# Turning the layer-normed tile by a DMA transpose, one tile later, in a two-layer graph kernel

### What does this kernel compute?

```python
# layer 0: of every row only the first 64 neighbours are kept
Ab = A > 0
keep = Ab & (jnp.cumsum(Ab.astype(jnp.int32), axis=1) <= 64)
cnt = keep.sum(axis=1, keepdims=True)
nb_mean = (keep @ X) / jnp.maximum(cnt, 1.0)
xj = leaky_relu(nb_mean @ W_nb.T + b_nb)
xi = leaky_relu(X @ W_line.T + b_line)
x = layernorm(x + xi + jnp.where(cnt > 0, xj, 0))
# layer 1: masked attention
Wh = h @ W + bW
e = leaky(Wh @ a1 + b1 [:, None] + (Wh @ a2 + b2)[None, :], 0.2)
e = jnp.where(adj > 0, e, -9e15)
x = layernorm(x + softmax(e, axis=1) @ Wh)
```

### What does the change do?

The eight TensorE transposes of a tile and ScalarE's copy of them are gone. SyncE issues one DMA transpose of `h_cut` into `hT` (`turn_h`), behind the mask transposes of the step. The product with the attention weights (`make_v`) of a tile is made one step later, behind the first quarter of the sums. ScalarE's cut of the product (`high_v`) now stands between its two halves of the mask flags, and VectorE's (`low_v`) behind the cut of h and ahead of the second `mask_places`.

```diff
--- before.py
+++ after.py
@@ -243,7 +243,7 @@
         leak_ready = sem("leak_ready")
         hh_ready, hl_ready = sem("hh_ready"), sem("hl_ready")
         hb_ready, hb_stored = sem("hb_ready"), [sem(f"hb_stored{i}") for i in range(2)]
-        h_transposed, hT_ready, v_done = sem("h_transposed"), sem("hT_ready"), sem("v_done")
+        h_turned, v_done = sem("h_turned"), sem("v_done")
         vh_ready, vl_ready, ab_ready = sem("vh_ready"), sem("vl_ready"), sem("ab_ready")
 
         shift_ready, mfirst_landed, b_spread, bpos_ready = sem("shift_ready"), sem("mfirst_landed"), sem("b_spread"), sem("bpos_ready")
@@ -773,6 +773,12 @@
 
                 for s in range(2):
                     sp.wait_ge(r_stored[s], 16 * (T // 2))
+                def turn_h(t):
+                    sp.wait_ge(hl_ready, t + 1)
+                    if t:
+                        sp.wait_ge(v_done, t)
+                    sp.dma_start_transpose(hT[:].rearrange("p h (k i) -> p (h k) i", i=P), h_cut[:].rearrange("p h d -> p (h d)")).then_inc(h_turned, 16)
+
                 for t in range(T):
                     load_r(t)
                     if t + 3 < T:
@@ -781,6 +787,8 @@
                     if t + 1 < T:
                         turn_keep(sp, t + 1, 0)
                         turn_keep(sp, t + 1, 1)
+                    if t:
+                        turn_h(t - 1)
                     if t + 3 < T:
                         sp.wait_ge(w_ready, 2 * (t + 2) + 2)
                         load_adj(sp, t + 3, 1)
@@ -795,6 +803,7 @@
                 sp.wait_ge(k_turned[1][1], 8 * T)
                 for k in range(CT):
                     sp.dma_start(m_first[:, k, :].bitcast(U16), m_dram[k]).then_inc(mfirst_landed, 16)
+                turn_h(T - 1)
                 for s in range(2):
                     sp.wait_ge(hb_stored[s], 16 * T // 2)
 
@@ -823,6 +832,10 @@
 
             @block.scalar
             def _(act):
+                def high_v(t):
+                    act.wait_ge(v_done, t + 1)
+                    nc.scalar.activation(halves(v_high, t), hw_v, ACT.Copy, scale=V_SCALE).then_inc(vh_ready, 1)
+
                 def step(t, u, prev=True, mask=True, nxt=True, main=True):
                     v = 1 - u
                     if prev:
@@ -844,10 +857,12 @@
                         nc.scalar.activation(xx[v][:, :], xx[v][:, :], ACT.Identity, scale=rstd[:, 0:1], bias=ln_offset).then_inc(h_ready, 1)
                         act.wait_ge(h_ready, t)
                         if not early(t, 2):
-                            act.wait_ge(h_transposed, t - 1)
+                            act.wait_ge(h_turned, 16 * (t - 1))
                         nc.scalar.activation(h_cut[:, 0, :], xx[v][:, :], ACT.Copy, scale=H_SCALE).then_inc(hh_ready, 1)
                     if mask:
                         mask_flags(act, t + 2, u, 0)
+                    if not early(t, 2):
+                        high_v(t - 2)
                     if is_step(t, T - 1):
                         act.wait_ge(shift_ready, 1)
                         for q in range(KNOWN // 4):
@@ -856,20 +871,22 @@
                                                  bias=b_shift).then_inc(bpos_ready, 1)
                     if mask:
                         mask_flags(act, t + 2, u, 1)
-                    if prev:
-                        act.wait_ge(h_transposed, t)
-                        if not early(t, 2):
-                            act.wait_ge(v_done, t - 1)
-                        nc.scalar.activation(hT[:].rearrange("p h d -> p (h d)"), bank[4][:, :].bitcast(F16), ACT.Copy).then_inc(hT_ready, 1)
-                    if prev:
-                        act.wait_ge(v_done, t)
-                        nc.scalar.activation(halves(v_high, t - 1), hw_v, ACT.Copy,
-                                             scale=V_SCALE).then_inc(vh_ready, 1)
+                    if is_step(t, T):
+                        high_v(T - 1)
 
                 run_steps(act, step)
 
             @block.vector
             def _(dve):
+                def low_v(t):
+                    dve.wait_ge(vh_ready, t + 1)
+                    nc.vector.scalar_tensor_tensor(out=halves(v_low, t), in0=hw_v,
+                                                   scalar=V_SCALE, in1=halves(v_high, t),
+                                                   op0=ALU.mult, op1=ALU.subtract).then_inc(vl_ready, 1)
+                    nc.vector.scalar_tensor_tensor(out=ab[:, :, bass.ds(t, 1)], in0=hw_ab.unsqueeze(2),
+                                                   scalar=sc[:, I_AB:I_AB + 1], in1=cab[:, 0:2].unsqueeze(2),
+                                                   op0=ALU.mult, op1=ALU.add).then_inc(ab_ready, 1)
+
                 def step(t, u, prev=True, mask=True, nxt=True, main=True):
                     v = 1 - u
                     if prev:
@@ -895,6 +912,8 @@
                         dve.wait_ge(hh_ready, t)
                         nc.vector.scalar_tensor_tensor(out=h_cut[:, 1, :], in0=xx[v][:, :], scalar=H_SCALE, in1=h_cut[:, 0, :],
                                                        op0=ALU.mult, op1=ALU.subtract).then_inc(hl_ready, 1)
+                    if not early(t, 2):
+                        low_v(t - 2)
                     if mask:
                         mask_places(dve, t + 2, u, 1)
                         mask_count(dve, t + 2, u)
@@ -907,14 +926,8 @@
                             nc.vector.tensor_tensor_reduce(out=junk_first[:, 0:KNOWN * P], in0=m_first[:, k, 0:KNOWN * P],
                                                            in1=b_pos[:, 0:KNOWN * P], scale=1.0, scalar=0.0, op0=ALU.mult,
                                                            op1=ALU.max, accum_out=rowm[:, k:k + 1]).then_inc(rowmax_ready, 1)
-                    if prev:
-                        dve.wait_ge(vh_ready, t)
-                        nc.vector.scalar_tensor_tensor(out=halves(v_low, t - 1), in0=hw_v,
-                                                       scalar=V_SCALE, in1=halves(v_high, t - 1),
-                                                       op0=ALU.mult, op1=ALU.subtract).then_inc(vl_ready, 1)
-                        nc.vector.scalar_tensor_tensor(out=ab[:, :, bass.ds(t - 1, 1)], in0=hw_ab.unsqueeze(2),
-                                                       scalar=sc[:, I_AB:I_AB + 1], in1=cab[:, 0:2].unsqueeze(2),
-                                                       op0=ALU.mult, op1=ALU.add).then_inc(ab_ready, 1)
+                    if is_step(t, T):
+                        low_v(T - 1)
 
                 run_steps(dve, step)
 
@@ -944,41 +957,34 @@
                         if t % 4 == 3:
                             last.then_inc(b_spread, 1)
 
+                def make_v(t):
+                    pe.wait_ge(h_turned, 16 * (t + 1))
+                    if not early(t, 1):
+                        pe.wait_ge(vl_ready, t)
+                        pe.wait_ge(ab_ready, t)
+                    for acc, cols in hw_at:
+                        for k in range(KB):
+                            for hx, hw in PASSES:
+                                last = nc.tensor.matmul(acc, hT[:, hx, k * P:(k + 1) * P], watt[:, hw, k, cols],
+                                                        start=(k == 0 and (hx, hw) == PASSES[0]), stop=(k == KB - 1 and (hx, hw) == PASSES[-1]))
+                    last.then_inc(v_done, 1)
+
                 def step(t, u, prev=True, mask=True, nxt=True, main=True):
-                    v = 1 - u
                     if main:
                         sums(t, u, 0)
+                        if not early(t, 2):
+                            make_v(t - 2)
                         if is_step(t, T - 1):
                             spread_b()
                         sums(t, u, 1)
+                        sums(t, u, 2)
+                        sums(t, u, 3)
                     if is_step(t, T):
+                        make_v(T - 2)
                         pe.wait_ge(ones_ready, 1)
                         pe.wait_ge(vl_ready, VSUM_HALF)
                         sum_v(0, VSUM_HALF)
-                    if main:
-                        sums(t, u, 2)
-                    if prev:
-                        pe.wait_ge(hl_ready, t)
-                        if not early(t, 2):
-                            pe.wait_ge(hT_ready, t - 1)
-                        dst = bank[4][:, :].bitcast(F16)
-                        for h in range(2):
-                            for k in range(KB):
-                                last = nc.tensor.transpose(dst[:, h * D + k * P:h * D + (k + 1) * P], h_cut[:, h, k * P:(k + 1) * P], ident16[:, :])
-                        last.then_inc(h_transposed, 1)
-                    if main:
-                        sums(t, u, 3)
-                    if prev:
-                        pe.wait_ge(hT_ready, t)
-                        if not early(t, 2):
-                            pe.wait_ge(vl_ready, t - 1)
```

(8 more changed lines are left out.)

### What did one profiled run look like?

One profiled execution on the slowest core, in us unless ns is written; L12 is line 12 of the kernel. 1 busy time (PEld: TensorE's weight loads), 2 busy tenths in 40 slices (PEclk: granted clock), 3 DMA queues, 4 the chain that ended last, 5 costly groups with the idle time before them and its releaser, 6 DMA issues. The chain is left out here.

```text
span 1663.2 us, 28305 instructions
## 1 busy us (share of the span) xinstructions
PE 1485.8 (89%) x10528; PEld 891.7 (54%) x10528; DVE 1203.8 (72%) x1879; ACT 966.0 (58%) x1777; POOL 196.8 (12%) x156
## 2 busy tenths in 40 slices
PE   3989978788888888888899589999999999999996
PEld 2444434344444444444445357676766676667664
DVE  4777875556655656465665398889898998989882
ACT  5743524444444544445443467687777878686973
POOL 1101102122222222322220000000000000000000
PEclk8999989999999999999999889999999999999998
DMA  5531346677766777667653412123131313131101
GB/s 208 196 102 50 106 125 185 184 206 205 220 190 184 225 205 208 188 194 224 188 153 95 108 51 52 52 54 97 44 98 50 101 50 101 47 104 25 63 27 51
DMA packets 248086, 208.64 MB, mean 125 GB/s; under 512 B 208224, under 2 KB 208224, under 8 KB 239840
## 3 DMA queue, kind: packets, MB, share of 16 engines
q1 hardware_dynamic: 239984, 181.71, 39.0%
q0 software_dynamic: 8048, 26.22, 4.0%
HBM read 115.61 MB, written 41.94 MB: 95 GB/s over the span
## 5 line engine op out<-in xcount | busy, mean ns | idle before, releaser
L930 PE MATMUL psum<-reg_ab,reg_c 128*128 128x512 f16 x2048 | 474.0, 392 | 7.7 <-PEq L384 7.7
L1330 PE MATMUL psum<-reg_ab 128*128 128x385 f16 x1024 | 336.0, 328 | 19.3 <-ACT reg_ab L1077 13.9
L930 PEld LDWEIGHTS psum<-reg_ab,reg_c 128*128 128x128 f16 x2048 | 204.8, 101 | 252.1 <-issue 36.8
L1331 PE MATMUL psum<-reg_ab 128*128 128x384 f16 x1024 | 335.4, 328 | 0.0
L1332 PE MATMUL psum<-reg_ab 128*128 128x385 f16 x1024 | 335.3, 327 | 0.0
L303 ACT ACTIVATE reg_c<-reg_c 128x512 uint8<-128x512 f16 x256 | 157.5, 618 | 160.8 <-DVE reg_c L292 160.8
L1070 ACT ACTIVATE reg_ab<-reg_ab,reg_c 128x512 f32<-128x512 f32 x256 | 170.2, 712 | 133.9 <-DVE reg_ab L1198 133.7
L1344 PE MATMUL psum<-reg_ab 128*128 128x128 f16 x1024 | 178.5, 219 | 0.0
L1343 PE MATMUL psum<-reg_ab 128*128 128x128 f16 x1024 | 178.5, 218 | 0.0
L1345 PE MATMUL psum<-reg_ab 128*128 128x128 f16 x1024 | 178.3, 218 | 0.0
L725 PE MATMUL psum<-reg_ab 128*128 128x512 f16 x768 | 174.0, 384 | 0.2 <-ACT reg_ab L510 0.2
(11 more groups left out here) (164 smaller groups left out, 1832.8 us busy)
## 6 DMA issues: line engine op xcount, KB each, us to landing
reg_c<-in_adj SPq DMA_DIRECT2D x64, 1024.0 KB, 6.1
m_scratch<-reg_c SPq DMA_DIRECT2D x64, 256.0 KB, 6.6
reg_c<-m_scratch SPq DMA_DIRECT2D x32, 512.0 KB, 3.9
r_scratch<-reg_ab POOLq DMA_DIRECT2D x32, 256.0 KB, 2.3
r_in<-r_scratch SPq DMA_DIRECT2D x32, 256.0 KB
hb_scratch<-xx POOLq DMA_DIRECT2D x32, 256.0 KB, 6.7
reg_c<-hb_scratch SPq DMA_DIRECT2D x8, 1024.0 KB, 5.6
reg_ab<-in_x SPq DMA_DIRECT2D x7, 1024.0 KB, 7.6
```

The costliest lines, as they stand in the source:

```text
L930: last = nc.tensor.matmul(bank[u][:, :], keepT[u][:, turned_at(j) * P:(turned_at(j) + 1) * P], y_parts[:, j, part, :], start=(j == 0 and p ...
L1330: nc.tensor.matmul(bank[k][:, 0:D + 1 - P], h, v_rows[:, j, P:D + 1], start=(g == 0 and jj == 0), stop=False, skip_group_check=True)
L1331: nc.tensor.matmul(bank[k][:, 0:D - P], h, v_low[:, j, P:D], start=False, stop=False, skip_group_check=True)
```

### How fast was the old version?

| | before |
|---|---|
| time, median of 3 runs | 1656.55 us (1645.34 to 1661.42) |
| profiled execution's own time | 1664.85 us |
| its span | 1663.2 us |
| TensorE matmul busy | 1485.8 us, 89% |
| VectorE busy | 1203.8 us, 72% |
| ScalarE busy | 966.0 us, 58% |
| GpSimd busy | 196.8 us, 12% |
| DMA, mean over the span | 125 GB/s |

### What did the forecast say?

The prediction took the once-per-tile loop through flag count, store, gather and scan as the bound: 20.5 to 22 us in every step against a mean of 21.1, plus 3 us at the end, giving 1664 us, range 1615 to 1715.

### Did it help?

Change in run time: +1.2%.

| | before | changed |
|---|---|---|
| median of 10 runs | 1649.91 us (1638.62 to 1661.42) | 1668.52 us (1665.0 to 1673.67) |
| ratio, 95% interval | | 1.0115 (1.0078 to 1.0152) |
| profiled execution's own time | 1664.85 us | 1665.61 us |
| its span | 1663.2 us | 1663.6 us |

The change costs 1.15%. Ratios leave out executions more than 1.5% above the fastest of the same kernel, so a ratio can differ a little from the quotient of two medians. The profiled execution of the kernel before was longer than any of its ten timed runs, so the two traces have equal spans although the medians lie 19 us apart; what follows compares single steps and doesn't subtract the spans.

A forecast was written before the change was run, and what follows sets the result against it.

The forecast's parts named there:

- TensorE's waits would not pay: One-tile-per-step stage: removing TensorE's two waits and transposes, 4.0 us a tile, would not give back some 130 us.
- Every step 20.5 to 22 us: Loop from one flag count through gather and scan to the next: 20.5 to 22 us, against a mean of 21.1.
- Two things lengthen this loop: Gather loop: low part of V adds up to 0.9 us, the DMA transpose of h about 1 us.
- the low part of V between the scan and the count: VectorE's work, now between the scan and the next flag count, lengthens the loop by up to 0.9 us.
- the DMA transpose of h: In the DMA queue ahead of a 1 MB load and the flag stores, it lengthens the loop by about 1 us.
- One thing may shorten it: First mask product comes before the gather's issue, which took 3.10 us instead of 0.99 in the long step.
- 3 us more for the last tile: End of the stage: the last tile waits for its DMA transpose, 3 us more.

### Why was the prediction right, and what its sum left out?

The forecast was 1664 us, with slower as the likeliest side; the kernel took 1668.52 us against 1649.91 us, ratio 1.0115. Faster, equal and slower had chances of 0.31, 0.31 and 0.38, so the side was hardly told; what the forecast did say is that the gain of 130 us, which TensorE's rows promise, would not come.

**The main cause of the measured outcome.** Not TensorE but a loop that closes once per tile sets the time: VectorE counts the tile's flags, the flags are stored, GpSimd gathers one block of them back, and the scan of that block leads to the next count. With the gather reading from adj instead, so that it waits for no store, the changed kernel took 1547.6 us and the kernel before 1604.48 us. In the changed kernel this loop is held at 21.3 us in every step by a 1 MB load. In the kernel before VectorE stood 3.5 us behind the count until ScalarE had cut the product with the attention weights. The change makes that product a step later, so the wait is gone, the first mask product starts 4 us sooner, and with it the load of adj's first half that waits for it: 5.4 us behind the count instead of 9.7. The gather can't follow, as it waits for the store of the flags until 6.8 us. Where the load is ahead, the gather lands only with it, and the scan starts 5.1 us (in the mean) behind the load's issue. With one wait added that holds this load back until the gather has landed, the changed kernel took 1639.71 us instead of 1668.52; nothing else was touched.

**How much of the loss is the load.** The kernel before has this collision too, in its long steps only, and gained from the same wait (1631.4 us). With the wait in both kernels the change still costs 1639.71 - 1631.4 = 8 us, where without it it costs 19. So the load is some 10 us of the loss, with the two figures from different chips.

**TensorE's waits would not pay.** Right. The forecast gave up the 130 us that they would be worth were TensorE the limit. The gain is there, 57 us of it (1604.48 - 1547.6), once the gather no longer waits for the store.

**Every step 20.5 to 22 us.** Right: the steps take 21.3 us in the mean. The kernel before mixed 16 short steps of 19.2 to 20.2 us, where the gather got ahead of the load, with 9 long ones of 23.5 to 24.6 us.

**"Two things lengthen this loop": the low part of V between the scan and the count, and the DMA transpose of h.** Both have their size, but not their effect. Scan to count grew by 1.4 us, not 0.9: 0.7 us for the new instructions, and 0.6 us because the mask product (L292) behind them took 2.91 us instead of 2.29, as GpSimd's addition now ran ahead of it. Yet moving the low part of V away gave only 6 us in all (1662.03 us), as the load then also started 0.8 us later. The transpose of h delayed the gather's issue by 1.0 us, the 1 us of the forecast, though the figure that the forecast took a quarter of, 3.9 us, is the landing of one mask transpose and not of the pair. Yet leaving it out gave 4 us in all (1664.1 us), because the scan followed the load and not the gather's issue. Only with the load held back was it worth 29 us (1610.97 against 1639.71 us).

**What the sum left out.** "One thing may shorten it: the first mask product now comes earlier than the gather's issue." That came true: the gather's issue takes 0.99 us in every step, where it took up to 3.1. But the forecast stopped at VectorE. The same earlier mask product also releases the 1 MB load, and that moved ahead of the gather. The term that is missing from the sum is this load. It held the step at 20.85 to 21.55 us whichever of the two counted terms was taken away, so the right time came partly by luck: a cost that was hidden stood in for one that was not seen.

**The end of the stage.** The forecast had 3 us more for the last tile. Its cut of h ended at 917.98 us and the product began at 921.14, 3.2 us; in the kernel before it was 917.25 to 919.04, 1.8 us. The extra is 1.4 us.

What stays open: the time of the kernel before spreads over 23 us in ten runs and that of the changed one over 9 us. That the number of long steps differs from run to run would explain it (one is some 4.5 us longer than a short one; the traced execution, 15 us above the median, had 9 long steps in 25), but only one execution of each was traced. Open too is where the 8 us come from that the change costs with the load held back in both kernels: in these two traces the mean steps are alike (20.2 and 20.1 us), and 5.2 us of the difference are there before the stage begins (its first sum starts at 240.43 and 235.27 us), in code that the change doesn't touch.

### What carries over to other kernels?

When an engine stops waiting, look at what its earlier finish releases, down to the DMA queue: a large load that starts 4 us sooner can land ahead of a small transfer that the critical loop waits for. When the removal of a suspected cost moves nothing, compare in all traces the distance from the wait's end to every event before it; here the one that stayed, at 5.07 to 5.34 us in the mean of six kernels (of the kernel before, its long steps), was that to the load. Both kernels gained from one wait that let the small transfer go first (the kernel before 0.9%, the changed one from 1.2% slower than it to 0.6% faster), without a change to any engine's work.

### What did the runs show of the hardware?

A gather on GpSimd's queue whose issue ended behind the start of the issue of a 1 MB load on SyncE's queue landed with that load. In the six kernels that kept the wait for the stores and had none added, between 285 and 830 us, 136 gathers ended their issue 0.8 us or more behind that start, and the scan that needs them began 4.8 to 7.6 us behind it (5.07 to 5.34 us in the mean of a kernel). The other 17, all in the kernel before, ended their issue 1.4 us or more ahead of it, and the scan began at most 0.5 us behind it; the one issued at 447.83 us was read 2.7 us later. The Trainium skill, DMA: Bandwidth & Descriptors, section "Queues, rings and completion order", says that a DMA engine serves the queues in turn, and that the write which raises a semaphore lands only after every earlier write of that engine, across its queues. By the second rule the gather's data may be there and its semaphore still wait for the load; the trace agrees with the moment, and no run here shows which of the two, data or semaphore, is late.

The gather's issue hung on 0.1 us. In the kernel before it took 0.99 us when it started at 447.83, 0.07 us ahead of VectorE's mask product (two inputs in SBUF), and 3.10 us when it started at 467.30, 0.05 us behind it. Wherever it started under the product, it ended no sooner than 0.85 us behind the product's end, in every kernel of this study where that happened. GpSimd's addition took 3.17 us when the same product had started before it; started ahead of the product it took 1.26 us, and then the product took 2.91 us instead of 2.29. The Trainium skill, SBUF — State Buffer, section "Who interferes with whom", has the rule that a VectorE instruction with two SBUF inputs contends with a GpSimd instruction that reads SBUF; the trace agrees for the addition, and shows it for the issue of an indirect gather as well.

TensorE's clock: at 630.66 us of the changed kernel, behind 3.54 us of idle time in one piece, the 16 matmuls of a quarter of the sums took 5.31 us at a granted clock of 0.67, between the levels of 1.2 and 2.4 GHz; at 455.67 us of the kernel before, behind 0.49 us of idle time and the transposes, they took 3.62 us at 1.00. The mean granted clock of the stretch from 300 to 800 us was 0.93 against 0.95 before, and 1.00 with the gather's wait for the stores gone. In this stretch of the changed kernel neither VectorE nor ScalarE waited for TensorE, so the slower matmuls cost nothing that the rows show.
